# Neighbour lists made for four tiles at a time, the program written out, rows dealt out as p*32+t, adjacency tiles loaded in one transfer each

**Profile.** How to read it: one execution, slowest core, us unless ns; L and a number is a source line. 1 busy time by engine, 2 the same in 40 slices (tenths; PEclk the granted TensorE clock), 3 DMA queues, 4 the chain that set the end, 5 groups by cost and what they waited for, 6 DMA issues and landing times.

```text
span 497.3 us, 9796 instructions
## 1 busy us (share of the span) xinstructions
PE 327.6 (66%) x2631; PEld 274.6 (55%) x2631; DVE 341.9 (69%) x1550; ACT 329.8 (66%) x503; POOL 279.1 (56%) x292
## 2 busy tenths in 40 slices
PE   0235658888788877788867736655658566666763
PEld 0124457767676666677656623654547555555652
DVE  5894668999889989899998441555655555555554
ACT  2957788888887987878333343666765766676662
POOL 0005434666566555566566317777776777777750
PEclk9988798999999999999979865799995998998898
DMA  9999999999999999997222112222222222233220
GB/s 275 404 393 408 376 360 398 350 340 378 352 347 328 312 330 350 340 329 161 47 55 53 38 37 54 55 64 59 65 64 58 67 63 62 64 62 67 62 53 18
DMA packets 40429, 95.72 MB, mean 192 GB/s; under 512 B 10960, under 2 KB 27472, under 8 KB 32208
## 3 DMA queue, kind: packets, MB, share of 16 engines
q1 hardware_dynamic: 31184, 76.42, 42.5%
q0 software_dynamic: 9216, 18.97, 16.7%
HBM read 89.04 MB, written 6.32 MB: 192 GB/s over the span
## 4 chain that ended last, share of the span: by engine, by line
DVE 28%; issue 21%; DMA 18%; POOL 15%; PE 9%; ACT 5%; DVEq 2%; POOLq 1%; SPq 0%
POOL G L417 15%; DMA G<-e_rows,idx 8%; DMA adj_in<-in_adj_dram 8%; ACT mask L447 3%; DVE S L636 2%; DVE keys L680 2%; DVE top L677 2%; DVE scan L629 2%; PE seg_ps L1149 1%; PE seg_ps L1050 1%; PE front_ps L1133 1%; DMA X<-in_x_dram 1%; ACT H L459 1%; DVE ge_s L761 1%; DVE X L652 1%
## 5 line engine op out<-in xcount | busy, mean ns | idle before, releaser
L417 POOL DMA_INDIRECT G<-h_rows,idx x144 | 139.0, 965 | 139.5 <-DVE idx L807 96.6
L417 POOL DMA_INDIRECT G<-e_rows,idx x144 | 140.0, 972 | 62.7 <-issue 41.4
L447 ACT ACTIVATE mask<-adj_in,minus_off 128x2048 bf16<-128x2048 int32 x64 | 127.6, 1995 | 12.6 <-DMA adj_in<-in_adj_dram 12.6
L1024 PE MATMUL front_ps<-mask,code_w 128*128 128x256 bf16 x512 | 65.7, 285 | 0.0
L543 ACT ACTIVATE adj_in<-gt_ps 128x640 f32<-128x640 f32 x32 | 22.5, 705 | 59.6 <-PE gt_ps L1141 59.6
L1024 PEld LDWEIGHTS front_ps<-mask,code_w 128*128 128x128 bf16 x512 | 52.4, 102 | 7.8
L476 ACT ACTIVATE scanT<-back_ps 128x640 f32<-128x640 f32 x32 | 22.3, 698 | 50.8 <-PE back_ps L1040 50.7
L629 DVE TENSOR_TENSOR_SCAN scan<-cut,gt_ps 128x640 f32<-128x640 bf16 x32 | 47.3, 1480 | 10.4 <-PE gt_ps L1034 6.2
L1133 PE MATMUL back_ps<-cst,G 128*128 128x128 f32 x160 | 33.0, 330 | 26.0 <-DMA G<-e_rows,idx 25.9
L1050 PE MATMUL seg_ps<-scanT,S 128*128 128x128 f32 x320 | 45.3, 291 | 6.2 <-ACT scanT L476 5.8
L1149 PE MATMUL seg_ps<-G,adj_in 128*128 128x128 f32 x320 | 44.4, 289 | 1.6 <-ACT adj_in L543 1.6
(11 more groups left out here) (152 smaller groups left out, 741.4 us busy)
## 6 DMA issues: line engine op xcount, KB each, us to landing
adj_in<-in_adj_dram SPq DMA_DIRECT2D x64, 1024.0 KB, 8.4
G<-h_rows,idx POOLq DMA_INDIRECT x144, 6.0
G<-e_rows,idx POOLq DMA_INDIRECT x144, 2.6
e_rows<-EN SPq DMA_DIRECT2D x16, 130.0 KB
X<-in_x_dram SPq DMA_DIRECT2D x4, 512.0 KB, 7.1
h_rows<-H SPq DMA_DIRECT2D x4, 512.0 KB, 9.0
out_dram<-O SPq DMA_DIRECT2D x32, 64.0 KB
cst<-in_constants_dram SPq DMA_DIRECT2D x1, 779.5 KB, 5.2
```

The source lines that it names most:

```text
L417: pool.indirect_dma_start(out=G[:, q, b, 0:width], out_offset=None, in_=table, in_offset=bass.IndirectOffsetOnAxis(ap=idx[q][:, k:k + 1], ...
L447: act.activation(mask[:, q, u, h * HALF:(h + 1) * HALF], adj_in[:, u, h * HALF:(h + 1) * HALF], ACT.Square, bias=minus_off[:, :], accum_ou ...
L1024: pe.matmul(keys, code_w[:, k, :], mask[:, q, u, k * GROUPS:(k + 1) * GROUPS], start=False, stop=False)
```

**Timings so far.**

| what | value |
| --- | --- |
| median of 3 runs | 500.46 us (499.57 to 501.04) |
| profiled execution, its own time | 499.12 us |
| its span | 497.3 us |
| busy: PE, DVE, ACT, POOL | 327.6, 341.9, 329.8, 279.1 us |
| mean granted TensorE clock | 0.922 of full |
| HBM read, written | 89.04 MB, 6.32 MB |
| gathers from h_rows, from e_rows | 144, 144 |

**Reference program.**

```python
adj = (symmetric bernoulli(0.000488) or eye).astype(int32)   # (4096, 4096)

h = relu(layernorm(x))                      # x: (4096, 128) f32
agg[r] = max over neighbours j of r of h[j] # masked max
x = x + agg

h = relu(layernorm(x))
e_new = h @ W.T
e = leaky_relu(e_new @ a1 + (e_new @ a2).T, 0.01)
e = where(adj > 0, e, -9e16)
x = x + relu(softmax(e, axis=-1) @ e_new)
```

**Patch.** Lists are made for a group of one or two pairs (`GROUPED`) instead of one pair: a group of two pairs takes 17 blocks, one of a single pair 9. The scan of a pair comes up to three steps after its keys are read (`BACK`), and there are 22 steps, all written out, as is the second pass. Row p*32+t of every table is in partition p (tile t), where it was row t*128+p. An adjacency tile is one transfer of 2 MB, which waits until both halves of its buffer have been read. Each group keeps its own indices, which the second pass uses again.

```diff
--- before.py
+++ after.py
...
-PBLOCKS = 2 * BLOCKS - 1
+MOST = 4
+GBLOCKS = SHARE * MOST + 1
...
-LEAD = 6
+GROUPED = (1, 1, 2, 2, 2, 2, 2, 2, 1, 1)
+GROUP_PAIRS = [list(range(sum(GROUPED[:g]), sum(GROUPED[:g + 1]))) for g in range(len(GROUPED))]
+GROUP_OF = [g for g, n in enumerate(GROUPED) for _ in range(n)]
+BACK = {2: [0], 3: [1], 15: [12], 16: [13], 17: [14], 18: [15], **{p + 3: [p] for p in range(2, 12)}}
 EARLY = 2
...
-        x_v = x.rearrange("(t p) d -> p t d", p=P)
-        out_v = out.rearrange("(t p) d -> p t d", p=P)
-        h_v = h_rows.rearrange("(t p) d -> p t d", p=P)
-        e_v = e_rows.rearrange("(t p) d -> p t d", p=P)
-        adj_v = adj.rearrange("(t p) n -> p t n", p=P)
-        diag_v = adj.rearrange("r n -> (r n)")[0:N * N:N + 1].rearrange("(t p) -> p t", p=P)
+        x_v = x.rearrange("(p t) d -> p t d", t=T)
+        out_v = out.rearrange("(p t) d -> p t d", t=T)
+        h_v = h_rows.rearrange("(p t) d -> p t d", t=T)
+        e_v = e_rows.rearrange("(p t) d -> p t d", t=T)
+        adj_v = adj.rearrange("(p t) n -> p t n", t=T)
+        diag_v = adj.rearrange("r n -> (r n)")[0:N * N:N + 1].rearrange("(p t) -> p t", t=T)
...
+        def span(g):
+
+            return GROUP_PAIRS[g][0] * 2, len(GROUP_PAIRS[g]) * 2
+
+        def closes(s):
+
+            return next((g for g, pairs in enumerate(GROUP_PAIRS) if pairs[-1] == s), None)
+
+        def back(s):
+            return BACK.get(s, [])
+
+        def place(t):
+
+            g = GROUP_OF[t // 2]
+            return g, t - span(g)[0]
...
-            def load_half(i, u, h):
+            def load_tile(i, u):
                 t = i * 2 + u
 
-                wait(sp, signed, (t - 2) * 2 + h + 1)
-                sp.dma_start(adj_in[:, u, h * HALF:(h + 1) * HALF],
-                             tile(adj_v, t, slice(h * HALF, (h + 1) * HALF))).then_inc(adj_loaded[u][h], 16)
+                wait(sp, signed, (t - 2) * 2 + 2)
+                sp.dma_start(adj_in[:, u, :], tile(adj_v, t)).then_inc(adj_loaded[u], 16)
 
             def load(i):
                 for u in range(2):
-                    for h in range(2):
-                        load_half(i, u, h)
+                    load_tile(i, u)
...
+            def fetch(table, width, half, g, freed):
+                t0, n = span(g)
+                for u in range(n):
+
+                    if g >= 2:
+                        old, m = span(g - 2)
+                        pool.wait_ge(freed, old + min(u + (u == n - 1), m - 1) + 1)
                     settled(pool, "pool")
-                    gather(h_rows, D, q, blocks)
-            steps(pool, step, PAIRS, 2, 0)
+                    gather(table, width, half, g, range(SHARE * u, SHARE * (u + 1) + (u == n - 1)))
+
+            for g in range(len(GROUPED)):
+                pool.wait_ge(idx_ready, g + 1)
+                if g == len(GROUPED) - 1:
+                    pool.wait_ge(signed, 2 * T)
+                fetch(h_rows, D, 0, g, gt_made)
             for q in range(2):
                 pool.wait_ge(emb_stored[q], 16 * PAIRS // 2)
-
-            def step1(i, q):
-                pool.wait_ge(idx2_ready, i + 1)
-                for u, blocks in enumerate((range(SHARE), range(SHARE, PBLOCKS))):
-
-                    wait(pool, num_made, i * 2 + u - 3)
-                    settled(pool, "pool")
-                    gather(e_rows, EW, q, blocks)
-            steps(pool, step1, PAIRS, 2, 0)
+            for g in range(len(GROUPED)):
+                fetch(e_rows, EW, 1, g, num_made)
...
+                g = closes(s)
+                if s < PAIRS:
+                    at = (s - GROUP_PAIRS[GROUP_OF[s]][0]) * 2
...
+                if g is not None:
+                    t0, n = span(g)
+                    w = n * SLOTS
+                    take = slice(t0, t0 + n)
+                    left = top[:, 0:n, :].rearrange("p u s -> p (u s)")
...
-                        m = link.did(dve.tensor_scalar(powr[:, v, :], left.bitcast(I32), 0x7F800000, None, ALU.bitwise_and))
-                    go()
-                    if take:
+                        m = link.did(dve.tensor_scalar(powr[:, v, 0:w], left.bitcast(I32), 0x7F800000, None, ALU.bitwise_and))
+                        go()
                         link.need(m)
-                        m = link.did(dve.tensor_tensor(rem[:, v, :], left, powr[:, v, :].bitcast(F32), ALU.subtract))
-                        left = rem[:, v, :]
+                        m = link.did(dve.tensor_tensor(rem[:, v, 0:w], left, powr[:, v, 0:w].bitcast(F32), ALU.subtract))
+                        left = rem[:, v, 0:w]
...
-                link.did(dve.tensor_scalar(carry[:, 1:2], list_ps[:, 2:3], -float(SHARE * P), 0.0, ALU.add, ALU.max))
-                link.did(dve.tensor_copy(NV[:, :, 0:19], above_ps[:, :, 0:19]))
-                link.need(1)
-                b = link.did(dve.tensor_tensor(pair(start, i), list_ps[:, 0:2], carry[:, :], ALU.add))
-                link.did(dve.scalar_tensor_tensor(pair(V, i, slice(16, 17)).rearrange("p u a -> p (u a)"), carry[:, :], first_row, list_ps[:, 0:2], ALU.mult, ALU.add))
+                a = link.did(dve.tensor_tensor_scan(begin[:, 1:n], list_ps[:, 4:4 + n - 1], base[:, 1:n], 0.0, ALU.add, ALU.max))
+                link.did(dve.tensor_copy(NV[:, 0:n, 0:19], above_ps[:, 0:n, 0:19]))
+                link.need(a)
+                a = link.did(dve.tensor_tensor(carry[:, 0:n], begin[:, 0:n], base[:, 0:n], ALU.subtract))
+                link.need(a)
+                b = link.did(dve.tensor_tensor(start[:, take], list_ps[:, 0:n], carry[:, 0:n], ALU.add))
+                link.did(dve.scalar_tensor_tensor(V[:, take, 16], carry[:, 0:n], first_row, list_ps[:, 0:n], ALU.mult, ALU.add))
                 link.need(b)
-                for u in range(2):
-                    ins = dve.tensor_scalar(ge_s[:, u, 2:E2], iota_e[:, :], start[:, bass.ds(i * 2 + u, 1)], None, ALU.is_ge)
-                    if u == 0:
+                for u in range(n):
+                    ins = dve.tensor_scalar(ge_s[:, u, 2:E2], iota_e[:, :], start[:, t0 + u:t0 + u + 1], None, ALU.is_ge)
+                    if u < n - 1:
...
-                    pe.matmul(keys, code_w[:, k, :], mask[:, q, u, k * GROUPS:(k + 1) * GROUPS], start=False, stop=False)
-                pe.matmul(keys[:, u * P:(u + 1) * P], neg_id[:, :], tile(code_w, i), start=False, stop=True).then_inc(keys_made, 1)
-            codes(0, 0, 0)
-            codes(0, 0, 1)
-
-            def turn_gathered(i, q, u):
-
-                wait(pe, scanned, i * 2 + u)
+                    pe.matmul(keys, code_w[:, k, :], mask[:, i % 2, u, k * GROUPS:(k + 1) * GROUPS], start=False, stop=False)
+                first = T - 1 - (i * 2 + u)
+                pe.matmul(keys, diag_w[:, :], diag_c[:, first:first + GROUPS], start=False, stop=True).then_inc(keys_made, 1)
...
+            def starts(g):
+                t0, n = span(g)
+                pe.wait_ge(counted, g + 1)
+                wait(pe, lists_taken, g)
+                cnt_h = V[:, t0:t0 + n, 18]
+                pe.matmul(list_ps[:, 0:n], tri[:, :], cnt_h, start=True, stop=True)
+                pe.matmul(list_ps[:, 4:4 + n], ones_h[:, :], cnt_h, start=True, stop=True)
+                pe.matmul(above_ps[:, 0:n, :], shift_w[:, 0, :], V[:, t0:t0 + n, :], start=True, stop=True)
+                pe.matmul(above_ps[:, 0:n, 16], shift_w[:, 1, :], cnt_h, start=True, stop=True).then_inc(start_made, 1)
+
+            def fill_lists(g):
+                t0, n = span(g)
+                pe.wait_ge(spans_made, g + 1)
+                for u in range(n):
+                    for b in range(BLOCKS):
+                        at = 8 + 20 * (u * BLOCKS + b)
+                        edges = slice(2 + b * P, 2 + (b + 1) * P)
+                        pe.matmul(list_ps[:, at:at + 19], ge_s[:, u, edges], V[:, t0 + u, 0:19], start=True, stop=False)
+                        ins = pe.matmul(list_ps[:, at:at + 19], ge_s[:, u, edges], NV[:, u, 0:19], start=False, stop=True)
+                ins.then_inc(lists_made, 1)
...
+                ps, es, g = back(s), back(s - 2), closes(s)
+                more = s + 1 < PAIRS
+                if ps:
+                    turn_gathered(ps[0], 0)
...
```

More of the change, by code:

```diff
@@ L303, in wait, with rows, landed @@
             eng.wait_ge(s, value)
[L305 to L312, removed]
-                for u in range(2):
[L314 to L325, removed]
+        def span(g):
[7 more added lines that the diff above has]
+            return g, t - span(g)[0]
+        def rows(g, half):
+            return G_last if half == 0 and g == len(GROUPED) - 1 else G[:, g % 2, :, :]
+        def landed(g, b, half):
+            use = lambda k, n: sum(1 for f in range(k) if f % 2 == g % 2 and b <= SHARE * span(f)[1])
+            return 16 * (use(g + 1, 0) + (use(len(GROUPED), 0) if half else 0))
         def pair(buf, i, cols=slice(None)):
@@ L372, in _, with step @@
```

(181 more changed lines are left out.)

446 lines of the change are left out of this document (195 added, 251 removed).

**Effect.** The edit cost 3.0% of the run time.

| what | before | after |
| --- | --- | --- |
| median | 500.39 us (499.57 to 501.04) | 515.74 us (513.72 to 518.07) |
| ratio, with its 95% interval | | 1.0299 (1.0239 to 1.0358) |
| profiled execution, and its span | 499.12, 497.3 us | 517.26, 515.4 us |
| busy: PE, DVE, ACT, POOL | 327.6, 341.9, 329.8, 279.1 us | 338.4, 326.3, 331.4, 266.3 us |
| mean granted TensorE clock | 0.922 | 0.888 |

The change made the kernel 3% slower.

A forecast was written before the change was run, and what follows sets the result against it. First stage taken as bound by a wait chain through VectorE's key reads, not loads alone, the second by GpSimd's gathers. 500.5 - 6 (first stage, net) - 11 (gathers) + 2 (drain) = 485.5 us; forecast 485, range 468 to 504.

The forecast's parts named there:

- the first stage isn't bound by the loads alone: First stage: the chain of waits returns each step to VectorE reading keys; ScalarE waited only 12.6 us for adjacency data.
- Loop written out, 8 us: First stage: written-out form gives back up to 1 us on each of eight loop steps, 8 us.
- Lists for four tiles, 18 us at best: First stage: fewer small VectorE operations and TensorE round trips, 1 to 2 us a pair over twelve grouped pairs.
- The loads "take most of it away", about 20 us: First stage: 2 MB loads free nothing until about 4 us of reading are done, leaving 6 us net of 26.
- 26 us of gains: First stage: 8 us from the written-out loop and 18 us at best from four-tile lists, before the loads' cost.
- 6 us of gain: First stage: the net gain left of 26 us after the cost of the 2 MB loads.
- Drain, 2 us longer: Between the stages: one step more to drain, about 2 us longer.
- Second pass, 138 gathers instead of 144, 11 us: Second stage, bound by GpSimd's gathers: 138 at 1.25 us make 172.5 us, about 11 us less.
- The way to slower: Loads: 2 MB with a long list step every second pair idle DMA about 2 us a pair; about 513 us.
- 32 us for the loads: In the slower case, the DMA idle cost over 16 pairs, against 19 us gained from loop and gathers.

**Why the prediction was wrong.**

The forecast was 485 us, range 468 to 504, and 0.76 for faster. The kernel took 515.74 us, 3% more than before.

**The cause.** The kernel is slower because an adjacency tile is handed over whole. The reads of its two halves take 2.0 us each, and ScalarE waits for TensorE and does other work between them (4.6 us from the end of one read to the end of the next in one step of the trace), and with one 2 MB load neither half may be refilled until both are read, nor read until both are there. With the loads alone put back to four of 1 MB a pair, the same kernel took 495.86 us, 20 us less and 0.7% under the kernel before. With two 1 MB transfers that keep the late order and the late read it took 518.86 us (511.18 to 519.38), so it isn't the size of the transfer. The DMA engines, 0.97 to 0.99 busy from 60 to 230 us before, were 0.83 to 0.86 busy after.

The Trainium skill, "Trainium Kernel Development and Optimization", Best Practices, advises to double-buffer so that transfer and compute overlap. The traces agree, by how long the reading engine waits: with four half-tiles in turn ScalarE waited 10.2 us in all for adjacency data, with two whole tiles 39.0 us. The Trainium skill's "DMA: Bandwidth & Descriptors", Bandwidth, gives as a rule transfers of at least 1 MiB; both sizes here satisfy it, and two of 1 MB under the timing of one of 2 MB ran no slower beyond their scatter (518.86 against 515.74 us).

**That the first stage isn't bound by the loads alone: right from about the sixth pair on, not before.** With lists for one pair the ten steps from the sixth pair on took 14.2 us each with loads of 1 MB and of 2 MB alike, and VectorE was busy for 13.18 us of such a step. In the first five steps the loads set the pace: all of the 12.6 us that ScalarE had waited for data in the kernel before fell before 90 us, and from 50 to 90 us its DMA engines had a share of 1.00.

**Loop written out, 8 us: a little too high, with the rows' new order in it.** With lists for one pair and 1 MB loads a step took 14.15 us, where the looped ones had taken 14.88, and the loading part ended 6.0 us earlier (229.5 against 235.5). The written-out loop and the new rows were not priced apart.

**Lists for four tiles, 18 us at best: the term that failed.** The work did fall, by 1.15 us a pair: VectorE was busy 24.06 us in a double step instead of 26.36. That is inside the 1 to 2 us that were estimated. But a double step took 28.62 us with four-tile lists and 28.31 without (both with 1 MB loads), and the loading part gained 1.6 us, 229.5 to 227.9, not 18. Even that may be scatter, as the second figure is from an execution 3.6 us under its kernel's median. Steps now alternate, in the stretch that was looked at between 11.25 and 17.37 us. In the short one ScalarE is busy 10.77 us of the 11.25, so that it can't be much shorter; in the long one no engine is busy for more than 14.71 of 17.37 us, as it holds the whole list, which passes from VectorE to TensorE and back, and four cuts. The saved work became idle time. How much of the long step is waiting in that chain was not measured apart.

**The loads "take most of it away", about 20 us: the size about right, the balance wrong.** By the medians, 2 MB loads cost 19.9 us (515.74 against 495.86), by the loading parts of the two profiled executions 24.8 us, some 5 of which is scatter between executions. The forecast set them against 26 us of gains of which 7.6 existed (6.0 and 1.6). So the loading part lost 17.2 us (24.8 - 7.6) where 6 us of gain had been left.

The cost has two places. The first five steps lose about 10 us with either kind of list: ScalarE began to read the sixth pair at 85.7 us instead of 76.3 with four-tile lists, at 89.4 instead of 78.6 with one-pair lists. There the loads set the pace (from 50 to 90 us the DMA engines were busy for a share of 1.01 with 1 MB loads and of 0.89 with 2 MB ones, both with one-pair lists), so that the time for which a buffer stands without an order is lost. After that even steps lose nothing more (141.7 against 141.5 us for ten), while steps that alternate lose 12.1 us (154.7 against 142.5) and 3.2 more on the last pair. The sizes fit: a 2 MB load landed in a median of 9.4 us with one-pair lists, and with the tile's 4 us of reads that is 13.4 us, which an even step of 14.15 us has room for, and the early steps of 11.4 to 13.2 us and a short step of 11.25 us have not; the short steps became ones of 12 to 13 us. A wait for data isn't by itself a loss: with one-pair lists the 2 MB loads raised ScalarE's waits from 7.9 to 31.9 us, and the loading part by 11.4.

**Drain, 2 us longer: mis-sized, 10.7 us.** With four-tile lists and 1 MB loads it took 70.5 us, with one-pair lists and 1 MB loads 62.2, with one-pair lists and 2 MB loads 60.5, and before 60.7. The one more step was forecast, its price was not: after the last list three pairs are left to be worked off instead of two, and in the changed kernel the pairs of the drain followed each other every 8.57 us (scans at 289.8, 298.4 and 306.9 us), not 2. The lists and the lag of the scan were only ever put back together, so the share of the lag rests on this reading of the trace.

**Second pass, 138 gathers instead of 144, 11 us: right, 9.8 us.** They start 1.27 us apart in the mean, before 1.29; the forecast had taken 1.25, the pitch where nothing holds them up. Between four-tile and one-pair lists drain and second pass about cancel (8.3 us more, 9.2 us less, both with 1 MB loads), which is why four-tile lists with 1 MB loads (495.86 us) end where one-pair lists with 1 MB loads do (494.91 us).

**The way to slower had the mechanism, and its total partly by luck.** It was that 2 MB loads with a long step every second pair leave the DMA engines idle about 2 us a pair, for 513 us. By their shares they idled 5.0 us in the double step of 32.14 us that was looked at, 2.5 a pair, where a step of the kernel before had 0.4. But its sum had 32 us for the loads, where 20 to 25 were measured, and left the longer drain out; the two errors largely cancel. It had been given a chance of 0.19. What should have raised it stood in the profile before: a landing of 8.4 us and two reads of 2.0 us, beside a step of 14 us, left little slack once the reads of a tile are pulled apart by other work, and the DMA engines were busy throughout.

**TensorE's clock is no more than a small part.** In the profiled executions its mean fell from 0.922 to 0.888, and was 0.922 with the 1 MB loads back. In the changed kernel's double step it was 0.87, between its levels of 1.2 and 2.4 GHz (0.5 and 1.0), where it was 1.00 in the like steps with 1 MB loads. The matmuls on the mask took 306 ns in the mean instead of 285, and were busy for 73.4 us instead of 65.7. Within one kernel the executions with the lower mean clock are mostly the longer ones. But the changed kernel's execution with the highest clock, 0.906, took 513.72 us, and with 1 MB loads the two with the lowest, 0.899, took 497.66 and 498.33 us. So at least 15 of the 20 us stand at no lower clock; how much of the rest came through the clock was not separated.

**What to carry to other kernels.**

The unit in which a buffer is handed over can cost as much as a whole optimization gains: before merging transfers, add up landing, all reads of the buffer and what the reading engine does and waits for between them, and compare with the shortest step, not the mean one, and with the steps at the start, where the loads may set the pace. Batching small work over two steps saves busy time but makes the steps uneven and the pipeline deeper; here it brought nothing by itself (495.86 against 494.91 us, both with 1 MB loads), and the deeper pipeline is paid once more in the drain. Whether more buffers would let it pay was not tried. Where a change bundles parts, price each by the stage that it acts in, and don't take a saving of busy time for a saving of time.

**What the runs showed of the hardware.**

Two transfers of 1 MB ordered together served as one of 2 MB did: the same late hand-over gave 518.86 us (511.18 to 519.38) and 515.74 us (513.72 to 518.07). From 50 to 90 us, where the loads set the pace, the DMA engines moved 399 to 409 GB/s in all with 1 MB loads whose 128 pieces of 8 KB lie 512 KB apart in memory, and 378 GB/s in the kernel before, with pieces 16 KB apart; no loss from the wider spacing shows. The indirect gathers kept their pitch of 1.25 us (0.95 busy and 0.30 between) wherever nothing held them up, in the looped and in the written-out program, and the second pass went mainly by their number: 183.0 to 184.3 us for 144, 173.8 to 175.5 us for 138.
